# The low part of the probabilities ahead of the gate's products on VectorE

## The edit

On VectorE, within each step of the loop, the low part of the unit three steps back is issued directly behind the addition of scores, ahead of the angle products, the gate's two products and the placing of the diagonals. Before, it was issued behind those three. Nothing else is altered.

```diff
             for step in range(0, LAST + 1):
                 if step < UNITS:
                     add_scores(step)
+                for k in due(step, LL, UNITS + 1):
+                    evac_low(k)
                 if step - 1 in ANGLES_AT:
                     turn_products(ANGLES_AT[step - 1])
                 for kind, j in pieces.get(step - 1, []):
...
                 if step - DIAG - 1 in ANGLES_AT:
                     place_diagonals(ANGLES_AT[step - DIAG - 1])
-                for k in due(step, LL, UNITS + 1):
-                    evac_low(k)
                 if step == 1:
```

## The program it belongs to

```python
xn = layernorm(x)                                   # x: (8, 512, 128)
# attention with relative positions, 16 heads of 8
q, k, val = xn @ Wq + bq, xn @ Wk + bk, xn @ Wv + bv
p = pe @ Wpos
AC = einsum('bihd,bjhd->bhij', q + u, k)
BD = relative_shift(einsum('bihd,jhd->bhij', q + v, p))
attn = softmax((AC + BD) / sqrt(128))
out1 = (attn @ val) @ Wf + bf
# mixture of 8 experts, two chosen per token
cw = normalised top-2 of softmax(xn @ Wr)
for e in range(8):
    x1, x3 = split(xn @ W13[e])                     # 344 columns each
    out2 += cw[:, e] * ((silu(x1) * x3) @ W2[e])
return x + out1 + out2
```

## Where the time went without the edit

| what | value |
|---|---|
| time, median of 3 runs | 220.08 us (219.58 to 221.24) |
| the profiled execution: its own time | 222.53 us |
| the profiled execution: span of the slowest core, and of all | 220.7 us, 214.1 to 220.7 us |
| TensorE matmul busy | 179.5 us, 81% |
| VectorE busy | 156.4 us, 71% |
| ScalarE busy | 140.4 us, 64% |
| GpSimd busy | 127.5 us, 58% |
| chain that ended last | TensorE 47%, VectorE 18%, issue 11%, GpSimd 10%, ScalarE 9%, DMA 3% |

### Its profile

The page is one execution under the profiler, slowest core; times in us unless marked ns, Lnnn a source line. Parts: engine busy times, 40 slices in busy tenths (PEclk is TensorE's granted clock), DMA queues, the critical chain, the costliest instruction groups (busy, mean ns, idle before and its releaser), DMA issues.

```text
span 220.7 us, 4946 instructions; the slowest of 8 cores (214.1 to 220.7 us)
## 1 busy us (share of the span) xinstructions
PE 179.5 (81%) x1716; PEld 121.2 (55%) x1716; DVE 156.4 (71%) x336; ACT 140.4 (64%) x264; POOL 127.5 (58%) x167
## 2 busy tenths in 40 slices
PE   0483886978396995999978888989979999998864
PEld 0140552645146653777647657657567676766653
DVE  0556546688678875587597696876877978769752
ACT  2556336567455787358768676686777874678852
POOL 8435423553228376149798598596986993465210
PEclk9998579999769997699999999999999999999997
DMA  6991063814963039220345352505500550000001
GB/s 136 275 288 32 0 190 107 260 42 168 196 124 160 3 90 199 82 110 3 96 191 193 100 190 88 201 2 193 190 3 0 195 190 4 0 4 0 3 0 48
DMA packets 8175, 24.03 MB, mean 109 GB/s; under 512 B 1176, under 2 KB 4184, under 8 KB 6104
## 3 DMA queue, kind: packets, MB, share of 16 engines
q1 hardware_dynamic: 7864, 23.45, 35.0%
q10 hardware_dynamic: 288, 0.28, 0.6%
HBM read 15.06 MB, written 8.67 MB: 108 GB/s over the span
## 4 chain that ended last, share of the span: by engine, by line
PE 47%; DVE 18%; issue 11%; POOL 10%; ACT 9%; DMA 3%; DVEq 0%; POOLq 0%; ACTq 0%
PE bank L716 8%; PE bank L684 6%; PE bank L669 6%; PE bank L655 5%; PE bank L728 5%; PE bank L638 3%; DVE hb L994 3%; PE bank L641 3%; DVE PTl L963 3%; DMA acc<-x 3%; PE bank L697 3%; ACT hb L507 2%; POOL xn L367 2%; DVE xn L853 2%; PE bank L595 2%
## 5 line engine op out<-in xcount | busy, mean ns | idle before, releaser
L496 ACT ACTIVATE bdr<-bdr,nmax 128x512 f32<-128x512 f32 x64 | 46.2, 722 | 24.6 <-DVE nmax L956 24.2
L963 DVE TENSOR_TENSOR PTl<-bank,PTh 128x512 f16<-128x512 f32 x64 | 43.6, 683 | 3.6 <-ACT PTh L501 3.5
L684 PE MATMUL bank<-tab,bdr 128*128 128x128 f32 x256 | 39.1, 276 | 3.8 <-DVE PTl L963 3.3
L501 ACT ACTIVATE PTh<-bank 128x512 f16<-128x512 f32 x64 | 37.4, 588 | 5.5 <-PE bank L684 5.3
L716 PE MATMUL bank<-xnT,w 128*128 128x512 f16 (+1 forms) x144 | 36.8, 393 | 1.7 <-DVE placed L890 1.3
L684 PEld LDWEIGHTS bank<-tab,bdr 128*128 128x128 f32 x256 | 28.7, 141 | 15.5 <-issue 10.2
L655 PE MATMUL bank<-slot_k,slot_qu 32*128 32x512 f16 x64 | 25.1, 392 | 12.0 <-DVE nmax L956 11.9
L386 POOL TENSOR_SCALAR hh<-hb 128x512 f16<-128x512 f32 (+1 forms) x24 | 14.8, 618 | 27.1 <-DVE hb L1002 26.3
L389 POOL TENSOR_TENSOR hl<-hb,hh 128x512 f16<-128x512 f32 (+1 forms) x24 | 27.8, 1157 | 2.0
L956 DVE CUSTOM_DVE_ANT_0 bdr<-bank,placed 128x512 f32<-128x512 f32 x32 | 22.0, 687 | 8.4 <-PE bank L669 8.1
L994 DVE SCALAR_TENSOR_TENSOR hb<-hb,bank 128x512 f32<-128x512 f32 (+1 forms) x24 | 16.5, 686 | 15.7 <-ACT hb L507 15.7
(11 more groups left out here) (129 smaller groups left out, 342.0 us busy)
## 6 DMA issues: line engine op xcount, KB each, us to landing
scratch<-bdw SPq DMA_DIRECT2D x8, 1026.0 KB, 7.3
bdr<-scratch SPq DMA_DIRECT2D x8, 1024.0 KB, 5.0
wstage<-W SPq DMA_DIRECT2D x8, 344.0 KB
w2stage<-W SPq DMA_DIRECT2D x8, 128.0 KB
trig_sb<-trig SPq DMA_DIRECT2D x1, 640.0 KB, 9.1
enc<-encoded SPq DMA_DIRECT2D x1, 513.0 KB, 11.3
w2stage<-W SPq DMA_DIRECT2D x8, 44.0 KB
tab<-table SPq DMA_DIRECT2D x1, 320.0 KB, 6.9
```

What stands on the lines that cost most here:

```text
L496: act.activation(e, e, ACT.Exp, bias=nmax[:, k % GU:k % GU + 1], scale=-1.0).then_inc(s["exp_done"], 1)
L501: act.activation(PTh[:, k % PTR, :], turned_bank(k)[:, :], ACT.Copy).then_inc(s["hi_made"], 1)
L684: mm = pe.transpose(turned_bank(k)[:, c * P:(c + 1) * P], scores_of(k)[:, c * P:(c + 1) * P], idf)
L963: V.tensor_tensor(PTl[:, k % PTR, :], turned_bank(k)[:, :], PTh[:, k % PTR, :], ALU.subtract).then_inc(s["lo_made"], 1)
```

## Forecast, written ahead of the run

TensorE, busy 81%, was taken as the chain mostly from 100 us, with VectorE as often before. Savings of 3.0 and 1.6 us, 4.6 together, about half lost, leave 2 us or more: 217.9 us, 80% between 215.3 and 221.0.

## On the chip

Slower: a run takes 1.3% more time than it did.

The changed kernel takes 223.75 us (median of 4 runs, 221.13 to 224.25), the kernel before 219.83 us (219.03 to 221.24). The ratio is 1.0126 with a 95% interval of 1.0073 to 1.0179: slower by 1.3%. Some executions of any of these kernels have the cores of one die at a lower clock and run some per cent longer; they stay in the medians and are left out of the ratios and their intervals. The profiled execution took 223.41 us, its slowest core 221.6 us.

The account below looks back on a forecast made before the run.

Parts of the forecast that it names:

- The low part moves into VectorE's waits for ScalarE's tanh and for the diagonal matmuls: VectorE in the loop: the low part fills 19 and 8 waits by 0.6 us, freeing 16 us, mostly off the path.
- Five of TensorE's twelve waits for late scores shorten by 0.6 us: TensorE in the loop: 3.0 us from late scores plus 1.6 us from a late low part, together 4.6 us.
- A gain of 2 us or a little more: Whole kernel: what is left of 4.6 us after about half comes back, giving 217.9 us.
- About half comes back: TensorE's own work and GpSimd's splits between 105 and 118 us, and TensorE's 0.83 clock, take back half of 4.6 us.
- Strongest way to slower: Twelve steps delay work GpSimd awaits by 0.6 us, 7.2 us in all; about 223 us; slower by over 1% given 0.14.

## Afterwards

### Why the prediction was wrong

The prediction was 217.9 us, with a range of 215.3 to 221.0 us and faster by over 1% called the likeliest. Measured were 223.75 us against 219.83 us before, ratio 1.0126.

The main cause: TensorE's granted clock falls to 1.2 GHz in more places, above all at a wait of 2.4 us for the scores of unit 16, in step 16 of the loop. It fell there on two of eight cores before and on all eight after, and the stretch from unit 16 to unit 18 grew from 6.25 to 7.98 us. With 32 matmuls whose result nothing reads put into this one wait, the changed kernel took 219.25 us, 0.9% less than the kernel before on the same chip (ratio 0.9913); with six waits filled in this way it took 216.43 us, 2.0% less (ratio 0.9797). The same six fills gave the kernel before nothing (ratio 1.0009).

- **The low part moves into VectorE's waits for ScalarE's tanh and for the diagonal matmuls, and the work behind it comes sooner.** Right. VectorE's waits for the tanh fell from 15.7 to 5.6 us, and TensorE's 3.3 us of waiting for the low part ahead of the transposes went. The waits for the diagonal matmuls fell only from 10.2 to 8.5 us.
- **Five of TensorE's twelve waits for late scores shorten by 0.6 us, 3.0 us in all, and half of its 3.3 us of waiting for the low part goes.** Not as said: on the slowest core the waits for scores stayed at 11.6 us in 13, from 11.9 us in 12, and the waits for the low part went whole. The two longest, 3.1 and 2.4 us, stand behind VectorE's work that waits for ScalarE.
- **A gain of 2 us or a little more.** Right at the full clock: the stretches of the loop sum to 2.2 us less at 2.4 GHz. The terms were not the ones named (0.3 us in place of 3.0, 3.3 us in place of 1.6), so that the sum came out as near is in part luck.
- **About half comes back, with the clock of 0.83 from 80 to 100 us among the limits.** This is the step that failed. It took the granted clock as given, as one more reason why a gain shrinks, and not as something that the change itself could move. The 0.83 was also that of the slowest core alone: on six of the eight cores the clock was full from 80 to 100 us, so there was much to lose there. The clock stood at 1.2 GHz for 16.4 us of the loop and its end before, and for 33.6 us after. By the stretches, means less full-clock times, falls cost the changed kernel 2.4 us in units 16 to 18, 1.1 in 24 to 28, 0.6 in 40 to 44 and 0.7 in 60 to 63. They cost the kernel before 0.5 us in the first of these and nothing in the others. That alone is 4.2 us more (worked out unrounded). Units 8 to 12, where four cores fell a second time, add 0.7 us (1.4 us against 0.8), together 4.9 us against the 2.2 us won.
- **Strongest way to slower: the low part ahead of work that GpSimd awaits, about 223 us.** The time was nearly met, the reason not: that is luck. Such losses exist, 0.6 us in units 32 to 36 and 0.5 us in 40 to 48 at the full clock, but they are inside the sum of 2.2 us gained. The changed order with its waits filled is faster than before.

Why nearly the same wait fells the clock in one kernel and not in the other: its place in time. The kernel before with a mere delay of 30 unread matmuls on TensorE four steps earlier, its order untouched, met this wait 0.9 us later by the delay, equally long at 2.33 us, and its clock fell on all eight cores instead of two. The other way round, with the new order in steps 0 to 16 alone the wait was the longer one of 2.44 us, and the clock held on two cores. The Trainium skill, TensorE: Matmul & The Clock Gate, section "Part 1: The HAM clock gate" (under "What's actually happening"), says that the window in which the monitor behind the clock works is free-running and isn't reset when a kernel starts, and that the point at which the clock changes there depends on where in it the first matmul lands. The trace agrees: one wait, 2.33 us on all eight cores of the kernel before, has two outcomes within one execution.

Chance doesn't even out here, though. All eight cores of both kernels have a fall that begins between 54 and 60 us, at the longest wait, of 3.1 us in step 8. Counted from the start of that common fall, the addition of unit 16 began 27.9 to 28.2 us later on the six cores where the kernel before held its clock. In the changed kernel, whose units 4 to 8 and 12 to 16 take 1.7 us less in all, it began 24.9 to 25.3 us later on three cores and 27.2 to 27.55 us later on five. Five kernels leave this wait unfilled (the two, the delayed one and those with the new order in the early or the late steps alone), which makes 40 cores. The twelve that held lie at 24.8 us or at 27.6 to 28.2 us, in the old order and in the new; the 28 that fell lie at 24.9 to 26.5, at 27.2 to 27.55 and at 28.5 to 29.1 us. So it is the distance that tells the two outcomes apart, and neither the order nor the length of the wait, and the change moved all eight cores to distances at which the clock falls. The delay shows that a shift alone does it; the sorting by distance was found in the traces afterwards and wasn't tested by itself.

What stays open is how much of the loss in each half of the loop is luck. With the new order in steps 0 to 16 alone the kernel lost 0.55%, in steps 17 to 65 alone 0.65%. In the second the later falls were on three cores only, and it was the slowest core that paid.

### What to carry to other kernels

Read the granted clock of all cores next to every change of order, also where only VectorE was touched: a row of equal matmuls that takes 0.52 in place of 0.33 us says at once that a gain was paid back in clock. Cut the loop at equal events and compare stretches at the same clock, and the worth of an order separates from the luck of its timing; here nearly all stretches agreed to 0.03 us between kernels that shared the order. Where TensorE has to wait for some 2 us in the middle of dense work, filling the wait with matmuls that nobody reads can be worth more than an order that gains 2 us: one such fill took the changed kernel from 1.3% slower to 0.9% faster. But fill, measure and compare both orders, for six fills gave the kernel before nothing.

### What the runs showed of the hardware that was not expected

- A wait of 2.3 to 2.4 us between dense work can take TensorE from 2.4 to 1.2 GHz, or not. In the kernel before it did on 2 of 8 cores, in the changed one on 8 of 8, and in the kernel before with the work ahead of the wait delayed by 0.9 us on 8 of 8.
- The price in this kernel: two steps took 7.98 us in place of 5.58 us. The 33 matmuls behind the wait took 3.25 us on every core that held its clock and 4.65 to 6.05 us in the changed kernel.
- The 32 unread matmuls of 128 x 128 took 1.95 us in the wait and didn't delay the matmul behind it, which still waited 0.63 us for VectorE.
- Falls may come in company. With the wait of step 16 filled, and so without the fall at 82 us, the mean of units 60 to 63, 115 us later, went from 6.28 to 5.60 us. That is one execution of each, and that the first fall caused the later one is not shown.
